# One attention block in a fused layer kernel: pieces of projection and output move to the heads without weighted sums, the wide PSUM bank becomes two, values are packed by 17 columns

## The chip, the cores and the metric

The kernel runs on one core of a Trainium2 chip. The metric is the device time of one execution in microseconds (us). Of the kernel before three runs are known: 3071.4, 3073.12 and 3073.18, with a median of 3073.12 us.

## The reference

Two layers work on `x` of shape (4, 512, 512): four batch elements of 512 rows. Each layer is a mixing block and a feed-forward block, each behind a layer norm, each added to `x` with a tanh gate:

```
x = x + tanh(g_xattn[0]) * mamba(ctx, layernorm(x))
x = x + tanh(g_ffn[0])   * top1_moe(layernorm(x))
x = x + tanh(g_xattn[1]) * attention(layernorm(x), ctx, pos)
x = x + tanh(g_ffn[1])   * top6_moe(layernorm(x))
```

The change touches the third line alone. Per batch element:

```
q = layernorm(x) @ Wq            # 512 rows, 32 heads of 16
k, v = split(ctx @ Wkv)          # ctx has 256 columns
q, k = rope(q, pos), rope(k, pos)
w = softmax(q @ k.T / 4)         # 512 x 512 for each head
out = concat_heads(w @ v) @ Wout + bout
```

## The kernel before

The attention block runs 128 heads in one long pipeline: four batch elements (numbered 0 to 3) of 32 heads, the heads of one element being the slots 0 to 31. A slot has four steps of 128 rows. Every engine walks through the same steps, its work for each written out by the program, and semaphores alone hold the engines together. TensorE, VectorE and ScalarE run their own list strictly in order.

A step of head n does the following. TensorE computes a first score matmul (`first_pass`) for the head six slots ahead, into banks 0 and 1 in turn; VectorE takes its row maxima (`maxima`). TensorE computes a second score matmul (`second_pass`) for head n, with the maxima as two more rows of the operand, into banks 2, 3 and 4 in turn, and ScalarE takes the exponential of it (`probabilities`). Queries and keys come as six bf16 parts from DRAM (`HK`): SyncE loads head n+9 at slot n, stores each finished chunk in the same queue, and moves the maxima of four heads into their operand (`move_max`) at each fourth slot.

Four heads make a group. Their weighted sums (`weighted`: values as weights, 32 columns for each head, probabilities as the moving operand, four column groups of bank 5) run for the group before, at steps 1 and 3 of slots 0 and 1 of four. So slots 0 and 1 of four carry two rounds of weighted sums each, and slots 2 and 3 none. Column 16 of each head's 32 value columns is one, which gives the softmax's denominator.

All the other work of TensorE lies in a plan (`attention_plan`), a table from step to pieces, written out by hand: for the next element the transposes of context rows ("ctx") and of normalised rows ("xn"), eight projection chunks ("y": four of keys in two pieces each, four of queries in four), and the values ("v", four pieces for each half of the heads); for the element before, transposes of the attention's result ("at") and the output projection ("out", sixteen pieces). For each group also a transpose of the maxima ("mt", step 1 of slot 2 of four) and of the sums ("turn", step 3 of the same slot). Projections and output rows go into one wide bank, 6 (`wide_bank`): the next one waits until VectorE has read the last. Everything else goes into one short bank, 7 (`short_bank`), with the same rule.

A projected chunk passes through several engines: ScalarE copies it with its halves swapped (`swapped`, one step after its end), VectorE multiplies by the cosines (`times_cos`, one step after), GpSimd multiplies by the sines and adds, ScalarE takes the high part (`high_part`, seven steps after) and the middle part (`middle_part`, ten steps after), GpSimd subtracts after each, and SyncE stores the parts (`store_parts`). Ahead of the first head stand 32 slots (`FIRST`) in which only element 0's plan runs; behind the last stand some slots (up to `LAST`) for the last output rows (`out_rows`, `residual`).

Of the kernel before, what the change touches and what calls it, by code (L numbers as in the profile page):

```python
# [9 lines left out]
ALU = mybir.AluOpType  # L10
# [1158 lines left out]
def attention_tables(nc, k, a, sb, sem, blk):  # L1169
# [121 lines left out]
def attention_plan():  # L1291


    plan = {}

    def put(base, slot, quarter, *what):
        plan.setdefault(4 * (base + slot) + quarter, []).append(what)

    for b in range(-1, B + 1):
        base = NH * b  # L1300
        if 0 <= b + 1 < B:
            n = b + 1
# [6 lines left out]
            for c, (x, j, at) in enumerate(((0, 0, ((2, 0), (3, 0))), (0, 1, ((3, 2), (4, 1))),  # L1309
# [16 lines left out]

NY = 8
CHUNKS = ((0, 0), (0, 1), (1, 0), (1, 1), (1, 2), (1, 3), (0, 2), (0, 3))
FIRST, LAST = -NH, HEADS + 15


def attention(nc, k, a, sb, sem, blk):

    PS, ident, X = k.PS, k.ident, k.X
    OB, LB, MB = 5, 6, 7
    plan = attention_plan()
    parts = sb("parts", [P, 2, 3, S], a.BF)
    yt, ysw = sb("yt", [P, 2, S]), sb("ysw", [P, 2, S])
# [97 lines left out]
    def _(pe):  # L1436
        PSb = PS[:, MB, :].bitcast(a.BF)
        readers = {"ctx": s.ctxE, "xn": s.xnE, "v": s.v, "at": s.atE, "mt": s.mrE, "turn": s.OO}
        short = {"read": None}
        wide = {"read": ()}  # L1440

        def short_bank(kind, count):

# [18 lines left out]
        def second_pass(n, t):  # L1462
            if n % GH == 0 and t == 0:
                g = n // GH
                pe.wait_ge(s.m[g % 2], 64 * (g // 2 + 1))
            u = TB * n + t
            if u >= 3:
                pe.wait_ge(s.P, u - 2)
            pe.matmul(PS[:, 2 + u % 3, :], a.kqT[0:KROWS + 2, n % KS, 0, t * P:(t + 1) * P], a.kqT[0:KROWS + 2, n % KS, 1, :], start=True, stop=True).then_inc(s.S2, 1)  # L1469

        def weighted(g, t):
            if t == 0:
                pe.wait_ge(s.v, TB * (g // GH + 1))
                if g >= 1:
                    pe.wait_ge(s.OE, g)
            pe.wait_ge(s.P, TB * (GH * g + GH - 1) + t + 1)
            for j in range(GH):
                n = GH * g + j
                last = pe.matmul(PS[j * VW:(j + 1) * VW, OB, :], a.V[:, g // GH % 3, t, n % (NH // 2), :], a.PT[:, n % PSLOT, t, :], start=(t == 0), stop=(t == TB - 1))
            if t == TB - 1:  # L1480
                last.then_inc(s.O, 1)

# [14 lines left out]
        def project(c, x, j, i, n):  # L1497
            b = c // NY
            if i == 0:
                wide_bank((s.t1, c + 1))  # L1500
# [5 lines left out]
            last = pe.matmul(PS[:, LB, :], W[:, i, j * P:(j + 1) * P], rows[:, i, :], start=(i == 0), stop=(i == n - 1))  # L1506
            if i == n - 1:
                last.then_inc(s.Y, 1)

# [14 lines left out]
        def out_rows(b, t, i):  # L1524
            if i == 0:
                pe.wait_ge(s.atE, TB * b + t + 1)
                wide_bank((s.bo, TB * b + t + 1))
            last = pe.matmul(PS[:, LB, :], rowsT[:, i, t * P:(t + 1) * P], a.Wo[:, i, :], start=(i == 0), stop=(i == DC - 1))
            if i == DC - 1:
                last.then_inc(s.op, 1)  # L1530

# [41 lines left out]
    def _(act):  # L1573
        def probabilities(n, t):
            u = TB * n + t
            if t == 0 and n >= PSLOT:
                act.wait_ge(s.O, (n - PSLOT) // GH + 1)
            act.wait_ge(s.S2, u + 1)
            act.activation(a.PT[:, n % PSLOT, t, :], PS[:, 2 + u % 3, :], ACT.Exp, scale=float(HD) ** -0.5).then_inc(s.P, 1)  # L1579

        def ctx_out(b, kd):
            act.wait_ge(s.ctxT, KD * b + kd + 1)
# [6 lines left out]
        def values_out(b, hh, t):  # L1589
            half = 2 * b + hh  # L1590
            act.wait_ge(s.vT, TB * half + t + 1)
            if half >= 3 and t == 0:
                act.wait_ge(s.O, GH * (half - 2))
            act.activation(a.V[:, half % 3, t, :, 0:HD], PS[:, MB, 0:D // 2].rearrange("p (h d) -> p h d", d=HD), ACT.Copy).then_inc(s.v, 1)

        def max_out(g):
            act.wait_ge(s.mT, g + 1)
# [4 lines left out]
        def swapped(c):  # L1602
            act.wait_ge(s.Y, c + 1)
            if c >= 2:
                act.wait_ge(s.y, c - 1)
            H = P // 2
            act.activation(ysw[0:H, c % 2, :], PS[H:P, LB, :], ACT.Copy)
            act.activation(ysw[H:P, c % 2, :], PS[0:H, LB, :], ACT.Copy).then_inc(s.sw, 1)

        def high_part(c):  # L1610
            act.wait_ge(s.y, c + 1)
# [34 lines left out]
    def _(dve):  # L1646
# [37 lines left out]
        def times_cos(c):  # L1684
            dve.wait_ge(s.sw, c + 1)
            dve.wait_ge(s.tab, 16 * (c // NY + 1))
            if c >= 2:
                dve.wait_ge(s.pl, c - 1)
            dve.tensor_tensor(yt[:, c % 2, :], PS[:, LB, :], a.tab[:, 0, :], ALU.mult).then_inc(s.t1, 1)

        def residual(b, t):
            m = TB * b + t
            dve.wait_ge(s.op, m + 1)
            if m >= 1:
                dve.wait_ge(s.res, m)
            dve.tensor_tensor(tmp[:, :], PS[:, LB, :], a.bout[:, :], ALU.add).then_inc(s.bo, 1)
            dve.wait_ge(s.bo, m + 1)
            dve.scalar_tensor_tensor(X[:, m, :], tmp[:, :], k.tg[:, 1:2], X[:, m, :], ALU.mult, ALU.add).then_inc(s.res, 1)

        for n in range(FIRST, LAST):  # L1700
            b, slot = n // NH + 1, n % NH
            for t in range(TB):
# [5 lines left out]
                    sums_out(n // GH - 1)  # L1708
                if n % GH == 3 and t == 1 and 0 <= n // GH - 1 < HEADS // GH:
                    divided(n // GH - 1)  # L1710
                if b < B and (slot, t) in ((13, 0), (13, 2), (14, 2), (15, 0)):
                    normal_rows(b, ((13, 0), (13, 2), (14, 2), (15, 0)).index((slot, t)))
# [448 lines left out]
```

## Time and profile before

The profiled execution took 3075.09 us; its span, from the first to the last instruction, is 3073.5 us.

| What | us |
|---|---|
| TensorE busy, whole kernel | 2386.6 (78%) |
| VectorE busy | 1557.5 (51%) |
| ScalarE busy | 1268.8 (41%) |
| GpSimd busy | 1001.2 (33%) |
| attention, from its first load to the next block | 1198.5 to 1997.6 |
| of it element 0, from its first second score to that of element 1 | 173.8 |
| element 1 | 188.6 |
| element 2 | 184.2 |
| element 3, to the last second score | 127.3 |

Busy time of TensorE is modelled from pipelined matmuls, and a busy engine is not one at its peak. The granted clock of TensorE is given as a share of full speed (2.4 GHz); 0.5 is its lower level. In the timeline a line is one instruction or a merged run of them, and behind it in brackets stands how long the engine had been idle and what ended that.

### The profile page before, as it was taken

What the parts mean: (1) busy time and instruction counts of PE and PEld (TensorE: products, weight loads), DVE (VectorE), ACT (ScalarE), POOL (GpSimd) and SP (SyncE); (2) the same over time, 40 slices, a digit from 0 to 9 for tenths busy, and PEclk for the clock granted to TensorE, in tenths of its full rate; (3) what the DMA queues carried; (4) which work ended last, traced back from release to release, by engine and by line L of the source; (5) the groups of instructions that cost most, each with busy time, mean ns of one, the idle gap of its engine ahead of it and who ended that gap; (6) DMA issues with size and microseconds to landing.
All of it is one profiled execution on the core that took longest, in us unless ns stands there. A gap on an engine that the chain in (4) does not pass through costs nothing. (4 is left out here: it accounts for less than half of the span.)

```text
span 3073.5 us, 38009 instructions
## 1 busy us (share of the span) xinstructions
PE 2386.6 (78%) x11549; PEld 1601.1 (52%) x11550; DVE 1557.5 (51%) x2180; ACT 1268.8 (41%) x2058; POOL 1001.2 (33%) x731
## 2 busy tenths in 40 slices
PE   5777666644999962788988889854439999999996
PEld 2222222533999951323323333253329999999996
DVE  6999999533555544355656657344312222222221
ACT  4666663223555521455546465412213232323232
POOL 3788886120000022413122030007503333333332
PEclk7999998655999985889989899955559999999998
DMA  5022020378655633322212131047977777777644
GB/s 195 15 103 81 29 110 0 112 279 310 224 207 190 227 111 113 114 60 91 76 58 86 43 100 45 11 175 248 374 277 204 188 202 176 186 191 186 145 76 106
DMA packets 198075, 439.73 MB, mean 143 GB/s; under 512 B 24790, under 2 KB 62690, under 8 KB 191768
## 3 DMA queue, kind: packets, MB, share of 16 engines
q1 hardware_dynamic: 166104, 367.27, 35.0%
q0 software_dynamic: 31872, 71.26, 10.8%
q8 instruction: 48, 0.79, 0.1%
q14 instruction: 51, 0.42, 0.0%
HBM read 288.46 MB, written 154.09 MB: 144 GB/s over the span
## 5 line engine op out<-in xcount | busy, mean ns | idle before, releaser
L2007 PE MATMUL PS<-W,xh 128*128 x1792 | 456.3, 327 | 17.6 <-SPq L1950 17.6
L1652 DVE TENSOR_REDUCE mx<-PS 128x1 f32<-128x512 f32 x512 | 341.8, 687 | 223.0 <-PE PS L1460 221.8
L1579 ACT ACTIVATE PT<-PS 128x512 f32<-128x512 f32 x512 | 296.9, 596 | 287.1 <-PE PS L1469 284.4
L361 PE MATMUL PS<-hC,ident 128*128 128x512 f32 x512 | 272.4, 661 | 140.4 <-DVE hC L580 140.4
L1966 POOL DMA_INDIRECT Y<-ob,slots x112 | 177.1, 1582 | 460.7 <-ACT ob L2076 356.2
L2007 PEld LDWEIGHTS PS<-W,xh 128*128 128x128 f32 x1792 | 314.3, 188 | 18.0 <-issue 18.0
L254 POOL TENSOR_TENSOR dB<-Bt,du 128x1024 f32<-128x1024 f32 x128 | 300.3, 2360 | 67.9 <-DVE PS L573 66.1
L573 DVE TENSOR_TENSOR_SCAN PS<-PS,dB 128x1024 f32<-128x1024 f32 x128 | 293.8, 2295 | 27.6 <-ACT PS L486 13.2
L2007 PE MATMUL PS<-W,xl 128*128 x896 | 287.6, 321 | 0.0
L361 PEld LDWEIGHTS PS<-hC,ident 128*128 128x128 f32 x512 | 94.7, 202 | 303.9 <-DVE hC L580 224.0
L2076 ACT ACTIVATE ob<-PS,slots 128x512 f32<-128x512 f32 x112 | 77.2, 689 | 413.9 <-PE PS L2018 213.7
L486 ACT ACTIVATE PS<-dt,A 128x511 f32<-128x511 f32 x256 | 165.7, 683 | 187.1 <-DVE PS L573 186.9
L2018 PE MATMUL PS<-W,hh 128*128 (+1 forms) x672 | 229.3, 395 | 1.5 <-DVE hl L2110 1.5
L2110 DVE TENSOR_TENSOR hl<-PS,hh 128x384 fp32r<-128x384 f32 x112 | 62.4, 558 | 313.5 <-ACT hh L2070 313.5
L1460 PE MATMUL PS<-kqT 96*128 96x512 bf16 x512 | 205.3, 403 | 20.4 <-DVE mx L1652 17.1
L1469 PE MATMUL PS<-kqT 98*128 98x512 bf16 x512 | 203.0, 400 | 4.9 <-DMA kqT<-mrow 4.1
L821 PE MATMUL PS<-ident,rawt 128*128 128x128 f32 (+1 forms) x384 | 91.5, 408 | 136.3 <-DMA rawdt<-in_L_ffn_w_down_dram 90.0
L2106 DVE TENSOR_TENSOR hf<-sg,PS 128x352 f32<-128x352 f32 x112 | 58.4, 521 | 262.5 <-PE PS L2007 262.5
L808 DVE TENSOR_TENSOR turnedt<-PS,turnedt 128x352 fp32r<-128x352 f32 (+2 forms) x176 | 100.0, 569 | 175.9 <-ACT turnedt L798 172.2
L798 ACT ACTIVATE turnedt<-PS 128x352 fp32r<-128x352 f32 (+2 forms) x176 | 87.9, 500 | 223.8 <-PE PS L821 178.3
L2007 PEld LDWEIGHTS PS<-W,xl 128*128 128x128 f32 x896 | 169.3, 189 | 0.0
L987 POOL DMA_DIRECT2D EO<-eo x8 | 5.9, 737 | 470.5 <-DVE eo L1133 470.5
(300 smaller groups left out, 4878.1 us busy)
## 6 DMA issues: line engine op xcount, KB each, us to landing
WX<-turnedt SPq DMA_DIRECT2D x16, 4352.0 KB, 15.2
W<-WX SPq DMA_DIRECT2D x272, 256.0 KB
w<-in_L_ffn_w_dram SPq DMA_DIRECT2D x64, 1024.0 KB, 7.5
HK<-parts SPq DMA_DIRECT2D x192, 128.0 KB, 1.8
kqT<-HK SPq DMA_DIRECT2D x128, 192.0 KB
Bt<-BCD SPq DMA_DIRECT2D x16, 1024.0 KB, 6.5
Ct<-BCD SPq DMA_DIRECT2D x16, 1024.0 KB, 4.4
rawdt<-in_L_ffn_w_down_dram SPq DMA_DIRECT2D x16, 704.0 KB, 17.9
```

The costliest lines, as they stand in the source:

```text
L254: pool.tensor_tensor(dB[:, g % 4], Bt[:, q, h * NP2:(h + 1) * NP2, :], du[:, n % 2:n % 2 + 1, :].to_broadcast([P, NP2, S]), ALU.mult).then ...
L361: last = pe.matmul(PS[:, YB, :], ident[:, :], hC[:, g % 2, j, :], start=False, stop=(r % CB == CB - 1 and j == NP2 - 1))
L486: last = act.activation(PS[:, 2 * (g % 2) + j, 1:S], dt[:, b % 2, c, 1:S], ACT.Exp, scale=A[:, c, st:st + 1])
L573: dve.tensor_tensor_scan(hh, PS[:, 2 * (g % 2):2 * (g % 2) + NP2, :].rearrange("p n t -> p (n t)"), dB[:, g % 4].rearrange("p n t -> p (n ...
L808: dve.tensor_tensor(piece(u, g, True)[2], PS[0:m, banks[(u * TURNS + g) % 2], 0:n], high.bitcast(F32), ALU.subtract).then_inc(s_low, 1)
L1460: pe.matmul(PS[:, u % 2, :], a.kqT[0:KROWS, n % KS, 1, t * P:(t + 1) * P], a.kqT[0:KROWS, n % KS, 0, :], start=True, stop=True).then_inc(s ...
L1469: pe.matmul(PS[:, 2 + u % 3, :], a.kqT[0:KROWS + 2, n % KS, 0, t * P:(t + 1) * P], a.kqT[0:KROWS + 2, n % KS, 1, :], start=True, stop=True ...
L1579: act.activation(a.PT[:, n % PSLOT, t, :], PS[:, 2 + u % 3, :], ACT.Exp, scale=float(HD) ** -0.5).then_inc(s.P, 1)
L1652: dve.tensor_reduce(mx[:, g % 2, t, n % GH:n % GH + 1], PS[:, u % 2, :], AX.X, ALU.max).then_inc(s.mx, 1)
L1966: pool.indirect_dma_start(k.Y, bass.IndirectOffsetOnAxis(ap=slots[:, b, 0:1].bitcast(U32), axis=0), ob[:, b % RING, :], None, bounds_check ...
L2007: last = pe.matmul(PS[:, 1 + 2 * (u % 2) + x, 0:F1], a[:, u % 2, c, :], weight(slot, at + (x * DC + c) * F1, F1), start=(c == 0 and n == 0 ...
L2018: last = pe.matmul(PS[:, 5 + u % 2, :], a[0:m, u % 2, f, :], weight(slot, at + f * D, D, m), start=(f == 0 and n == 0), stop=(f == NF - 1 ...
```

## The change

It has four parts. The plan puts pieces on steps 0, 1 and 2 of slots 2 and 3 of four, three to a slot, and moves the "xn" transposes to slots 16 and 17; the values of half 0 go to slots 2 and 3, those of half 1 to 27, 30 and 31. Bank 4 goes over from the second scores to the projections and output rows, which now alternate between banks 4 and 6 in the order of the plan; each waits for the reader of the use before the last, and a second score waits for the probabilities of two steps back. `times_cos` runs two steps after a chunk's end instead of one. The values are packed by 17 columns; the weights are still 32 columns wide and reach into the next head's columns, and one memset to 1.0 covers the whole tile.

```
+VP = HD + 1
-        pool.memset(a.V[:, :, :, :, HD:], 0.0).then_inc(s_set, 1)
-        pool.wait_ge(s_set, 3)
-        pool.memset(a.V[:, :, :, :, HD:HD + 1], 1.0).then_inc(s_set, 1)
+        pool.memset(a.V[:, :, :, :], 1.0).then_inc(s_set, 1)
...
-                put(base, 14 + t // 2, (0, 2, 2, 3)[t], "xn", n, t)
-                put(base, 24 + t, 2, "v", n, 0, t)
-                put(base, 28 + t, 2 * (t // 3), "v", n, 1, t)
-            for c, (x, j, at) in enumerate(((0, 0, ((2, 0), (3, 0))), (0, 1, ((3, 2), (4, 1))),
-                                            (1, 0, ((16, 0), (16, 2), (17, 0), (17, 2))), (1, 1, ((18, 0), (18, 2), (19, 0), (19, 2))),
-                                            (1, 2, ((20, 0), (20, 2), (21, 0), (21, 2))), (1, 3, ((22, 0), (22, 2), (23, 0), (23, 2))),
-                                            (0, 2, ((24, 0), (25, 0))), (0, 3, ((26, 0), (27, 0))))):
+                put(base, 16 + t // 2, 2 * (t % 2), "xn", n, t)
+                put(base, (2, 3, 3, 3)[t], (2, 1, 2, 3)[t], "v", n, 0, t)
+                put(base, (27, 27, 30, 31)[t], (1, 2, 2, 2)[t], "v", n, 1, t)
+            for c, (x, j, at) in enumerate(((0, 0, ((2, 0), (2, 1))), (0, 1, ((15, 1), (15, 2))),
+                                            (1, 0, ((18, 0), (18, 1), (18, 2), (19, 0))), (1, 1, ((19, 1), (19, 2), (22, 0), (22, 1))),
+                                            (1, 2, ((22, 2), (23, 0), (23, 1), (23, 2))), (1, 3, ((26, 0), (26, 1), (26, 2), (27, 0))),
+                                            (0, 2, ((30, 0), (30, 1))), (0, 3, ((31, 0), (31, 1))))):
...
-                    put(base, 6 + 2 * t + i // 2, 2 * (i % 2), "out", n, t, i)
+                    m = DC * t + i
+                    put(base, (6, 7, 10, 11, 14, 15)[m // 3], m % 3, "out", n, t, i)
...
-FIRST, LAST = -NH, HEADS + 15
+FIRST, LAST = -NH, HEADS + 17
-    OB, LB, MB = 5, 6, 7
+    OB, MB = 5, 7
+    LONG = (4, 6)
...
+    uses = [what[:2] if what[0] == "y" else ("out", TB * what[1] + what[2]) for step in sorted(plan) for what in plan[step]
+            if what[0] in ("y", "out") and last_piece(what)]
+    def long_use(kind, count):
+        return uses.index((kind, count))
+    def long_bank(kind, count):
+        return PS[:, LONG[long_use(kind, count) % 2], :]
...
+        wide = {0: None, 1: None}
-        def wide_bank(*read):
-            for reader in wide["read"]:
-                pe.wait_ge(*reader)
-            wide["read"] = read
+        def wide_bank(u, sem, count):
+            if wide[u % 2]:
+                pe.wait_ge(*wide[u % 2])
+            wide[u % 2] = (sem, count)
...
-            if u >= 3:
-                pe.wait_ge(s.P, u - 2)
-            pe.matmul(PS[:, 2 + u % 3, :], ...
+            if u >= 2:
+                pe.wait_ge(s.P, u - 1)
+            pe.matmul(PS[:, 2 + u % 2, :], ...
...
-                last = pe.matmul(PS[j * VW:(j + 1) * VW, OB, :], a.V[:, g // GH % 3, t, n % (NH // 2), :], ...
+                last = pe.matmul(PS[j * VW:(j + 1) * VW, OB, :], a.V[:, g // GH % 3, t, n % (NH // 2) * VP:n % (NH // 2) * VP + VW], ...
...
-                if b < B and (slot, t) in ((13, 0), (13, 2), (14, 2), (15, 0)):
+                if b < B and (slot, t) in ((15, 0), (15, 2), (16, 2), (17, 0)):
...
-                for kind, *x in finished(TB * n + t - 1):
+                for kind, *x in finished(TB * n + t - 2):
                     if kind == "y":
                         times_cos(x[0])
-                    elif kind == "out":
+                for kind, *x in finished(TB * n + t - 1):
+                    if kind == "out":
                         residual(x[0], x[1])
...
-        a.V, a.PT = sb("V", [P, 3, TB, NH // 2, VW]), sb("PT", [P, PSLOT, TB, S])
+        a.V, a.PT = sb("V", [P, 3, TB, NH // 2 * VP + VW - VP]), sb("PT", [P, PSLOT, TB, S])
```

## Rows read from the trace of the kernel before

**Rows 1.** Stretches of element 1, four heads each: us, engines' busy time, clock

```profile
core 0: us, PE busy (x) PEld busy (x) DVE busy (x) ACT busy (x) POOL busy (x), PEclk, DMA share, GB/s
1464.00:1485.10 21.10, 17.96 (x87) 6.26 (x86) 13.03 (x23) 11.98 (x23) 2.53 (x2) 0.92 0.32 95
1485.10:1506.30 21.20, 19.16 (x99) 7.72 (x98) 14.30 (x23) 14.80 (x28) 7.12 (x6) 0.99 0.21 66
1506.30:1527.00 20.70, 19.81 (x89) 6.75 (x88) 14.68 (x26) 9.84 (x18) 0.00 (x0) 1.00 0.26 78
1527.00:1555.70 28.70, 22.64 (x97) 8.94 (x97) 16.98 (x30) 11.85 (x21) 0.00 (x0) 0.78 0.15 40
1555.70:1581.30 25.60, 23.03 (x89) 7.40 (x88) 12.69 (x22) 11.74 (x21) 3.31 (x3) 0.84 0.07 19
1581.30:1606.10 24.80, 21.67 (x89) 6.97 (x89) 13.69 (x24) 14.43 (x26) 9.70 (x9) 0.93 0.23 75
1606.10:1633.40 27.30, 21.76 (x97) 8.51 (x95) 14.22 (x25) 17.11 (x33) 10.38 (x10) 0.94 0.36 113
1633.40:1652.60 19.20, 16.51 (x89) 6.86 (x89) 12.49 (x22) 11.05 (x22) 5.50 (x5) 1.00 0.38 116
sum 188.60, PE 162.54 PEld 59.41 DVE 112.09 ACT 102.80 POOL 38.54; mean PE 20.32 PEld 7.43 DVE 14.01 ACT 12.85 POOL 4.82
```

**Rows 2.** Same view: heads 20-23 of element 2; heads 4-7, 8-11, 16-19 of element 3

```profile
1767.00:1790.10 23.10, 19.97 (x89) 6.82 (x89) 13.63 (x24) 14.37 (x26) 9.62 (x9) 1.00 0.25 79
...
1851.70:1869.50 17.80, 17.66 (x97) 7.27 (x96) 12.30 (x22) 11.51 (x21) 0.00 (x0) 1.00 0.16 47
1869.50:1890.30 20.80, 19.91 (x89) 6.83 (x89) 14.77 (x26) 9.94 (x18) 0.00 (x0) 1.00 0.14 39
...
1909.90:1924.60 14.70, 13.23 (x73) 3.64 (x73) 11.67 (x22) 9.37 (x17) 0.00 (x0) 1.00 0.20 56
```

**Rows 3.** Timeline of a head with weighted sums and pieces: start, duration, instruction

```profile
1569.18 1.02 PE L1506 MATMUL PS<-rowsT,Wq 128*128 128x512 f32 x2
1570.04 0.38 PE L1460 MATMUL PS<-kqT 96*128 96x512 bf16 x1
...
1570.57 0.16 PEld L1479 LDWEIGHTS PS<-PT,V 128*32 128x32 f32 x8 [0.43 <-issue]
1570.57 1.07 PE L1479 MATMUL PS<-PT,V 128*32 128x512 f32 x8
```

**Rows 4.** Groups of instructions by line: busy us, mean ns, idle before and releaser

```profile
L1652 DVE TENSOR_REDUCE mx<-PS 128x1 f32<-128x512 f32 x512 | 341.8, 687 | 223.0 <-PE PS L1460 221.8
L1579 ACT ACTIVATE PT<-PS 128x512 f32<-128x512 f32 x512 | 296.9, 596 | 287.1 <-PE PS L1469 284.4
...
L1607 ACT ACTIVATE ysw<-PS 64x512 f32<-64x512 f32 x26 | 15.5, 594 | 1.1 <-PE PS L1506 0.5
```

**Rows 5.** Waits in element 1: who waited for whom, us, times, longest

```profile
PE PS L1506 <- DVE yt L1689: 8.2, 5, 2.2
...
PE PS L1514 <- ACT mrow L1600: 1.2, 1, 1.2
...
PE PS L1543 <- ACT V L1594: 1.1, 1, 1.1
```

**Rows 6.** Timeline ahead of the first head, to the first second score

```profile
1232.21 5.62 PE L1506 MATMUL PS<-rowsT,Wq 128*128 128x512 f32 x8 [0.78 <-ACT rowsT L1587]
...
1245.50 1.16 POOL L1433 TENSOR_TENSOR parts<-yt,parts 128x512 bf16<-128x512 f32 x1 [1.86 <-ACT parts L1618]
...
1252.91 1.16 POOL L1433 TENSOR_TENSOR parts<-yt,parts 128x512 bf16<-128x512 f32 x1 [1.79 <-ACT parts L1618]
...
1256.90 1.78 SPq L1395 DMA_DIRECT2D kqT<-HK  x2
...
1290.23 0.39 PE L1469 MATMUL PS<-kqT 98*128 98x512 bf16 x1 [2.73 <-DMA kqT<-mrow]
```

**Rows 7.** Waits in element 3: second scores for probabilities

```profile
PE PS L1469 <- ACT PT L1579: 0.6, 2, 0.3
```

**Rows 8.** Timeline of the last output row

```profile
1991.28 3.67 PE L1528 MATMUL PS<-Wo,rowsT 128*128 128x512 f32 x8 [0.87 <-DVE tmp L1696]
```

More of the change, by code:

```diff
@@ L1439, in _ @@
         short = {"read": None}
-        wide = {"read": ()}
+        wide = {0: None, 1: None}
         def short_bank(kind, count):
@@ L1466, in second_pass @@
             u = TB * n + t
-            if u >= 3:
-                pe.wait_ge(s.P, u - 2)
-            pe.matmul(PS[:, 2 + u % 3, :], a.kqT[0:KROWS + 2, n % KS, 0, t * P:(t + 1) * P], a.kqT[0:KROWS + 2, n % KS, 1, :], start=True, stop=True).then_inc(s.S2, 1)
+            if u >= 2:
+                pe.wait_ge(s.P, u - 1)
+            pe.matmul(PS[:, 2 + u % 2, :], a.kqT[0:KROWS + 2, n % KS, 0, t * P:(t + 1) * P], a.kqT[0:KROWS + 2, n % KS, 1, :], start=True, stop=True).then_inc(s.S2, 1)
         def weighted(g, t):
@@ L1478, in weighted @@
                 n = GH * g + j
-                last = pe.matmul(PS[j * VW:(j + 1) * VW, OB, :], a.V[:, g // GH % 3, t, n % (NH // 2), :], a.PT[:, n % PSLOT, t, :], start=(t == 0), stop=(t == TB - 1))
+                last = pe.matmul(PS[j * VW:(j + 1) * VW, OB, :], a.V[:, g // GH % 3, t, n % (NH // 2) * VP:n % (NH // 2) * VP + VW], a.PT[:, n % PSLOT, t, :], start=(t == 0), stop=(t == TB - 1))
             if t == TB - 1:
@@ L1499, in project @@
             if i == 0:
-                wide_bank((s.t1, c + 1))
+                wide_bank(long_use("y", c), s.t1, c + 1)
                 if x:
@@ L1505, in project @@
             W, rows = (a.Wq, rowsT) if x else (a.Wk, ctxT)
-            last = pe.matmul(PS[:, LB, :], W[:, i, j * P:(j + 1) * P], rows[:, i, :], start=(i == 0), stop=(i == n - 1))
+            last = pe.matmul(long_bank("y", c), W[:, i, j * P:(j + 1) * P], rows[:, i, :], start=(i == 0), stop=(i == n - 1))
             if i == n - 1:
@@ L1526, in out_rows @@
                 pe.wait_ge(s.atE, TB * b + t + 1)
-                wide_bank((s.bo, TB * b + t + 1))
-            last = pe.matmul(PS[:, LB, :], rowsT[:, i, t * P:(t + 1) * P], a.Wo[:, i, :], start=(i == 0), stop=(i == DC - 1))
+                wide_bank(long_use("out", TB * b + t), s.bo, TB * b + t + 1)
+            last = pe.matmul(long_bank("out", TB * b + t), rowsT[:, i, t * P:(t + 1) * P], a.Wo[:, i, :], start=(i == 0), stop=(i == DC - 1))
             if i == DC - 1:
@@ L1578, in probabilities @@
             act.wait_ge(s.S2, u + 1)
-            act.activation(a.PT[:, n % PSLOT, t, :], PS[:, 2 + u % 3, :], ACT.Exp, scale=float(HD) ** -0.5).then_inc(s.P, 1)
+            act.activation(a.PT[:, n % PSLOT, t, :], PS[:, 2 + u % 2, :], ACT.Exp, scale=float(HD) ** -0.5).then_inc(s.P, 1)
         def ctx_out(b, kd):
@@ L1593, in values_out @@
                 act.wait_ge(s.O, GH * (half - 2))
-            act.activation(a.V[:, half % 3, t, :, 0:HD], PS[:, MB, 0:D // 2].rearrange("p (h d) -> p h d", d=HD), ACT.Copy).then_inc(s.v, 1)
+            act.activation(a.V[:, half % 3, t, 0:NH // 2 * VP].rearrange("p (h d) -> p h d", d=VP)[:, :, 0:HD], PS[:, MB, 0:D // 2].rearrange("p (h d) -> p h d", d=HD), ACT.Copy).then_inc(s.v, 1)
         def max_out(g):
@@ L1606, in swapped @@
             H = P // 2
-            act.activation(ysw[0:H, c % 2, :], PS[H:P, LB, :], ACT.Copy)
-            act.activation(ysw[H:P, c % 2, :], PS[0:H, LB, :], ACT.Copy).then_inc(s.sw, 1)
+            act.activation(ysw[0:H, c % 2, :], PS[H:P, LONG[long_use("y", c) % 2], :], ACT.Copy)
+            act.activation(ysw[H:P, c % 2, :], PS[0:H, LONG[long_use("y", c) % 2], :], ACT.Copy).then_inc(s.sw, 1)
         def high_part(c):
@@ L1688, in times_cos @@
                 dve.wait_ge(s.pl, c - 1)
-            dve.tensor_tensor(yt[:, c % 2, :], PS[:, LB, :], a.tab[:, 0, :], ALU.mult).then_inc(s.t1, 1)
+            dve.tensor_tensor(yt[:, c % 2, :], long_bank("y", c), a.tab[:, 0, :], ALU.mult).then_inc(s.t1, 1)
         def residual(b, t):
@@ L1695, in residual @@
                 dve.wait_ge(s.res, m)
-            dve.tensor_tensor(tmp[:, :], PS[:, LB, :], a.bout[:, :], ALU.add).then_inc(s.bo, 1)
+            dve.tensor_tensor(tmp[:, :], long_bank("out", m), a.bout[:, :], ALU.add).then_inc(s.bo, 1)
             dve.wait_ge(s.bo, m + 1)
@@ L1710, in _ @@
                     divided(n // GH - 1)
-                if b < B and (slot, t) in ((13, 0), (13, 2), (14, 2), (15, 0)):
-                    normal_rows(b, ((13, 0), (13, 2), (14, 2), (15, 0)).index((slot, t)))
-                for kind, *x in finished(TB * n + t - 1):
+                if b < B and (slot, t) in ((15, 0), (15, 2), (16, 2), (17, 0)):
+                    normal_rows(b, ((15, 0), (15, 2), (16, 2), (17, 0)).index((slot, t)))
+                for kind, *x in finished(TB * n + t - 2):
                     if kind == "y":
                         times_cos(x[0])
-                    elif kind == "out":
+                for kind, *x in finished(TB * n + t - 1):
+                    if kind == "out":
                         residual(x[0], x[1])
```

## The prediction

> **What bounds the kernel now.** The end of the span is a chain through the expert matmuls at the bottom of the kernel, which the change does not touch. The attention block lies well before it and is closed by a barrier of all engines, so whatever it saves or loses moves everything behind it one for one. I read it in this order: busy time in stretches of four heads, the waits in the same stretches, the timeline of single heads, and then the timeline of the two ends.
>
> The stretches of batch element 1 [rows 1] are the first thing to see: the same sixteen score steps (four heads of four) take 19.2 us in one place and 28.7 in another. Four heads of element 3 without any piece take 14.7 [rows 2]. The difference is what is packed beside them. Two things make it up. TensorE runs its queue in order: a step is two score matmuls, about 0.43 us; a piece of projection or output adds 0.86 (1569.18 to the next score matmul at 1570.04); a round of weighted sums adds 1.07 [rows 3]. Heads 0 and 1 of four hold two such rounds each, so TensorE is full there (2 x 1.07 + 4 x 0.43 = 3.9), while heads 2 and 3 wait for VectorE's maxima, 4 x 0.69 each plus its other work [rows 4]. A piece beside weighted sums costs its full 0.86; beside bare heads it is partly hidden. The second thing is waits in the same queue: a projection that waits for the one wide bank, 8.2 us in five waits of element 1, and users of the short bank on neighbouring steps, 1.1 to 1.2 us each [rows 5]. Where these pile up the granted clock also falls, to 0.78 and 0.84 [rows 1], towards the 1.2 GHz level. So attention is bound by TensorE's order and not by any engine's total: VectorE and ScalarE have room in all rows.
>
> **The pieces.** The new plan has six pieces in each pair of bare heads (2, 3 of four) and none beside weighted sums. What pieces cost in bare heads: element 3's second four heads hold four output pieces, all in bare heads, and four rounds of transposes (an estimate of 0.43 each, four times 128 of the 512 columns of a score matmul at half its rate); they take 17.8 [rows 2]. 14.7 + 4 x 0.86 + 1.7 would be 19.8, so 2.0 us of the pieces vanish in TensorE's slack. Its next four hold eight pieces, four of them beside weighted sums: 14.7 + 8 x 0.86 - 2.0 = 19.6 against 20.8 seen [rows 2], most of the rest being a wait for the output row's bank, which the second bank removes. Six pieces in bare heads: 14.7 + 5.2 - 2.0 = 17.9; I take 18.0 as the base.
>
> To it come the waits of the new order. Values now stand in heads 2, 3, 27, 30 and 31, on steps next to the transposes of maxima and sums, with which they share the short bank; each hand-over between neighbouring steps is 1.1 to 1.2 us [rows 5]. Where a projection ends on the step of the maxima's transpose, ScalarE copies its two halves first, 2 x 0.59 [rows 4], and the hand-over is 2.4. ScalarE's high part also waits for GpSimd, whose chain per chunk is 7.4 us (1245.50 to 1252.91) [rows 6]; chunks 6 and 7 now end four steps apart and 3 and 4 five, some 5 us. With only two banks for the second scores TensorE stands soon after ScalarE: I estimate 2.7 and 1.3 us. Per four heads of element 1:
> - heads 0-3: 18.0 + 0.9 (two context transposes) + 2.7 + hand-overs 2.4 + 1.1 + 1.2 + 1.1 + 1.1 = 28.5, before 21.1
> - 4-7: 18.0 + 1.7 = 19.7, before 21.2
> - 8-11: 18.0, before 20.7
> - 12-15: 18.0, before 28.7 (its transposes of normalised rows leave, and with them the pile on the short bank)
> - 16-19: 18.0 + 1.7 = 19.7, before 25.6
> - 20-23: 18.0 + 1.2 = 19.2, before 24.8
> - 24-27: 18.0 + 1.3 + 1.2 + 1.1 = 21.6, before 27.3
> - 28-31: 18.0 + 2.4 + 1.1 + 0.3 = 21.8, before 19.2
>
> Sum 166.5 against 188.6 [rows 1]. To this comes the clock. Heads 20 to 23 have the same 89 matmuls in elements 1 and 2, 24.8 us at 0.93 and 23.1 at 1.00 [rows 1, 2]: 0.07 of clock costs 1.7 us. Element 1's shortfalls add up to 0.60, some 14 us. The long stands that remain are in heads 0-3 and 28-31, so I keep 4 us, and 3.5 for what I have not listed (the output row's two VectorE instructions, which fall on the step of the division). That is 174 for element 1, 14.6 less. Element 2 takes 184.2 before (table of the profile above) and gains 10.2. Element 0 has no output pieces: its heads 4 to 15 take 14.7, 14.7 and 15.2 instead of 19.7, 18.0 and 18.0, so 163 against 173.8, 10.8 less. Element 3 has only these: 17.7 (with the 2.7 of the chunk before it) + 19.7 + 18.0 + 16.2 (four pieces) + 54.2 for its last sixteen heads, unchanged, + 1 = 126.8 against 127.3. Together 36 us.
>
> **The third bank for the second scores** is given up for the second wide bank. A second score now waits for the probabilities of two steps back, not three. Queued behind it are the first score of the next step, on which VectorE waits, and the pieces. In regular steps this costs nothing: a probability takes 0.6 us and begins about 0.5 after its score, and two steps take at least 2 x 0.69 by the maxima [rows 4]. With three banks the wait reached TensorE for 0.6 us in all of element 3 [rows 7]. Its price is in the 4.0 us per element above; from below nothing, from above the first rival.
>
> **The front end.** Before the first head TensorE runs every projection in order. The first second score comes at 1290.23 [rows 6]. Today chunk 2 starts at 1232.21, because the copies of the turned rows stand behind chunk 1's parts on ScalarE, is finished by GpSimd at 1246.66, and SyncE still stores chunk 3 before it loads head 0 at 1256.90 [rows 6]. In the new order chunk 3's store comes four heads' slots later, and the first scores stand before chunk 5 instead of within chunk 7. The values of half 0 run early, in idle time; they delay chunk 1 by four times 2.4 us, but chunk 2 then waits only for its rows. I put its end at 1236 (now 1237.8), GpSimd's end at 1244, its stores issued in 2.8, landing, head 0 loaded by 1251. From there 24 steps of maxima are 24 x 0.69 = 16.6, with three rotations and hand-overs 21; the maxima's move waits in SyncE's queue behind chunk 5's store, 1251 + 21 = 1272. Second scores from 1273, 17 us earlier. Bounds: 10, if the clock stays low through all projections, and 22, if it does not.
>
> **The back end.** Each of the last output rows waits for the addition of the one before: 3.67 us of matmuls and 0.87 of idle [rows 8], a cadence of 4.55. With two banks the eight matmul records follow each other at 8 x 0.43 = 3.43. Three waits go: 3.4 us. The rotation moves one step later on VectorE, which costs nothing, since it waits for ScalarE's halves anyway.
>
> **Values by 17 columns.** The 32 columns loaded now begin at any multiple of 17, and fifteen of them belong to the next head, in rows of the sum that nobody reads. The eight loads of a round take 0.16 us ahead of the matmuls [rows 3]. No row shows such a start. From below nothing; if they doubled and stood in the path, 128 x 0.16 = 20 us. I take nothing, the row nearest being a load of the same 32 columns. The copy of the values writes the same 256 elements a partition; one memset replaces two on GpSimd, under the tables that other engines still prepare.
>
> **Sum.** 36 + 17 + 3.4 = 56.7. The profiled execution took 3075.09; 3075.1 - 56.7 = 3018.4; it stands 2.0 above the median of the runs, so 3016.
>
> **Rivals.**
> 1. The two-bank ring makes it slower. Place: the second scores' wait, after every ScalarE instruction that is no probability. Per element ScalarE is busy 102.80 us [rows 1], of which 128 x 0.596 = 76.3 are probabilities [rows 4]; the other 26.5 would stand on TensorE's path, 80 us for three elements: 3016 + 80 = 3096. It outweighs the gain once more than 57/80, seven tenths, of that work reaches TensorE. For it: the ring loses a third of its depth. Against: the 0.6 us [rows 7], and four to twelve steps between such instructions. 0.08.
> 2. The heads gain nothing and only the two ends do: 3073.1 - 20.4 = 3053. The hand-overs on the short bank would have to cost 2.4 instead of 1.2, ten per element, and VectorE to stand with them. For it: heads 0-3 and 28-31 do get worse by my own count. Against: the wide waits and the pile in heads 12 to 19 are gone in any case. 0.18.
> 3. The clock. It stands at 1.00 in element 3, where score matmuls change banks all the time, and at 0.78 to 0.84 only where the queue stands [rows 1, 2]. If all 24 groups with pieces ran at 0.84 (now 0.925 on average), 0.085/0.07 x 1.7 = 2.1 us each, 50 us: 3066. The Trainium skill (TensorE: Matmul & The Clock Gate, section "A second HAM failure mode: psum-queue depth-cycling") has a rule for this case and against the change: a TensorE that cycles through PSUM banks and idles a little between groups of matmuls loses time as its clock swings between the two levels. By that rule more bank cycling would mean 3066; the trace agrees only where the idle time is long. 0.06.
> 4. The stalls I listed hide beside VectorE's arrears, and the clock stays up: some 9 us per element less, 2990. 0.06.
>
> **How the numbers follow.** My forecast has 0.62, at 3016. The range takes in rivals 2 and 4: 2990 to 3054; rival 1 and most of 3 lie outside, with part of the forecast's own tails. About 0.2% (6 us) is what a measurement of this kernel can tell from no change. Faster: 0.62 + 0.18 + 0.06 and most of rival 3, 0.90. Same 0.03, slower 0.07.
>
> **What would show it.** Stretches of four heads between 18 and 20 us where pieces stand alone, over 25 in heads 0-3; no TensorE wait for the rotation within the heads; the first second score near 1273; the last output rows 3.4 us apart. Wrong would be: second scores waiting for probabilities by more than 5 us per element, weighted sums' loads visibly longer, or groups of pieces at 20 and above with the clock at 1.00.

## The result, and the profile after

The changed kernel takes 3045.19 us (median of 4 runs, 3044.65 to 3046.67): 0.9911 of the time before, interval 0.9894 to 0.9928. It gains 28 us where 57 were forecast. It lies inside the range, between the forecast and the second rival. The profiled span went from 3073.5 to 3043.7 us.

The first two lines of the page after, and one group of its fifth part (line, engine, instruction, count; busy us, mean ns; idle time before, with its releaser):

```profile
span 3043.7 us, 38007 instructions
...
PE 2380.1 (78%) x11549; PEld 1607.6 (53%) x11550; DVE 1557.4 (51%) x2180; ACT 1266.9 (42%) x2058; POOL 1001.8 (33%) x730
...
L1480 PE MATMUL PS<-kqT 98*128 98x512 bf16 x512 | 201.9, 397 | 18.4 <-ACT PT L1590 16.9
```

The shares say little; the second scores' idle time does say something: 16.9 us of waiting for probabilities over the stage is the idle time that the two-bank ring lets through to TensorE. What such a wait does to the clock is not in it.

Where the time went is read from five marks in the timelines of both kernels. The first second score moved from 1290.2 to 1272.9 (17.3 us gained), the last from 1963.8 to 1934.3, so the heads between them gained 12.2. From there to the next block's first instruction it is 31.3 instead of 33.8 us (2.5), and the untouched rest took 2.2 longer in this execution. 17.3 + 12.2 + 2.5 - 2.2 = 29.8, the difference of the spans. The two ends paid nearly what was forecast; the heads paid 12 of 36.

Element by element (from its first second score to the next element's): 159.6, 186.3, 184.2 and 131.4 us, forecast 163, 174, 174 and 126.8. The stretches of element 1 show where, against [rows 1]. Columns: window and its us, busy time of each engine with its count, granted clock (1.00 is 2.4 GHz), DMA.

```profile
1432.50:1471.60 39.10, 29.58 (x102) 12.05 (x100) 14.00 (x24) 15.73 (x31) 9.66 (x8) 0.67 0.30 93
1471.60:1494.80 23.20, 21.42 (x101) 8.47 (x100) 13.51 (x23) 13.28 (x24) 2.31 (x2) 0.89 0.20 60
1494.80:1512.40 17.60, 17.60 (x85) 6.14 (x84) 13.09 (x24) 8.99 (x16) 0.00 (x0) 1.00 0.15 45
1512.40:1531.70 19.30, 18.12 (x85) 6.13 (x84) 15.24 (x27) 10.50 (x19) 0.00 (x0) 1.00 0.16 44
1531.70:1551.10 19.40, 19.40 (x101) 7.83 (x100) 14.60 (x27) 14.41 (x26) 5.57 (x5) 1.00 0.19 55
1551.10:1570.40 19.30, 17.79 (x85) 6.23 (x85) 13.60 (x23) 11.82 (x22) 6.70 (x6) 1.00 0.35 108
1570.40:1592.90 22.50, 18.77 (x89) 6.92 (x88) 13.48 (x24) 14.28 (x26) 9.68 (x8) 1.00 0.34 105
1592.90:1618.80 25.90, 22.10 (x89) 8.66 (x88) 13.45 (x23) 13.05 (x25) 4.85 (x4) 0.80 0.21 64
sum 186.30, PE 164.77 PEld 62.43 DVE 110.98 ACT 102.06 POOL 38.76; mean PE 20.60 PEld 7.80 DVE 13.87 ACT 12.76 POOL 4.84
```

The five stretches at clock 1.00 are within 1.3 us of their forecasts (18.0, 18.0, 19.7, 19.2, 21.6). The three below 1.00 are not: 39.1 for 28.5, 23.2 for 19.7, 25.9 for 21.8. Heads 0 to 3 and 28 to 31 hold six of the eight values, and heads 4 to 7 follow them; heads 24 to 27 hold the other two, at 1.00.

TensorE's waits in the same window, against [rows 5]: who waited for whom, us, times, longest.

```profile
PE PS L1525 <- ACT mrow L1611: 5.2, 2, 2.6
PE PS L1480 <- ACT PT L1590: 3.4, 2, 2.5
PE PS L1525 <- ACT V L1605: 3.2, 3, 1.1
PE PS L1525 <- DVE at L1686: 2.4, 2, 1.3
...
PE PS L1554 <- ACT V L1605: 2.1, 2, 1.1
PE PS L1554 <- ACT mrow L1611: 1.3, 1, 1.3
PE PS L1532 <- ACT V L1605: 1.1, 1, 1.1
```

The projections' wait for the rotation, 8.2 us before, is gone. Hand-overs on the short bank remain: L1525 is the values, L1554 and L1532 the transposes around them. They are about as long as forecast, 2.6 behind ScalarE's two copies and 1.1 to 1.3 elsewhere, 15.3 us together (14.2 in the prediction's list). Their sum is hardly new: the same view of the kernel before has 13.7 us of them in element 1, none longer than 1.3. New are the two of 2.6 and the places.

What they do to the clock shows in the timeline of heads 30 to 34 (start, us, instruction, idle before and releaser):

```profile
1423.12 1.10 PE L1525 MATMUL PS<-Wv,ctxT 128*128 128x256 f32 x4 [2.61 <-ACT mrow L1611]
...
1425.72 1.08 PE L1554 MATMUL PS<-ident,osb 128*128 128x128 f32 x4 [1.05 <-ACT V L1605]
...
1427.02 0.63 PE L1480 MATMUL PS<-kqT 98*128 98x512 bf16 x1
...
1429.24 0.38 PE L1480 MATMUL PS<-kqT 98*128 98x512 bf16 x1
...
1442.99 0.61 PE L1480 MATMUL PS<-kqT 98*128 98x512 bf16 x1 [2.49 <-ACT PT L1590]
...
1450.57 0.38 PE L1480 MATMUL PS<-kqT 98*128 98x512 bf16 x1
1453.56 2.05 PE L1525 MATMUL PS<-Wv,ctxT 128*128 128x256 f32 x4 [2.61 <-ACT mrow L1611]
...
1457.51 1.09 PE L1554 MATMUL PS<-ident,osb 128*128 128x128 f32 x4 [1.05 <-ACT V L1605]
...
1461.38 2.05 PE L1525 MATMUL PS<-Wv,ctxT 128*128 128x256 f32 x4 [1.07 <-DVE at L1686]
...
1463.64 0.63 PE L1480 MATMUL PS<-kqT 98*128 98x512 bf16 x1
```

A score matmul of 0.38 us takes 0.63 after the waits of 2.61 and 1.05, is back at 0.38 two us later, is slow again after the wait of 2.49, and is back once more by 1450.57. From 1453.56, behind the next wait of 2.61, it stays slow, through every value and hand-over, and the values take 2.05 instead of 1.10. That is the lower of the two levels, 1.2 GHz.

The front end, against [rows 6], in two rows of TensorE's timeline:

```profile
1225.49 13.22 PE L1517 MATMUL PS<-rowsT,Wq 128*128 128x512 f32 x24 [0.78 <-ACT rowsT L1598]
...
1247.79 0.61 PE L1471 MATMUL PS<-kqT 96*128 96x512 bf16 x1 [9.08 <-DMA kqT<-HK]
```

And the last two output rows, against [rows 8], in VectorE's:

```profile
1959.53 0.69 DVE L1707 TENSOR_TENSOR tmp<-PS,bout 128x512 f32<-128x512 f32 x1 [1.95 <-PE PS L1539]
...
1962.96 0.69 DVE L1707 TENSOR_TENSOR tmp<-PS,bout 128x512 f32<-128x512 f32 x1 [1.95 <-PE PS L1539]
```

Three chunks of projections now run in one stretch, and the output rows stand 3.43 us apart.

### The profile page after: what moved, and what is told of

It is laid out like the page before. It is cut to its first block and busy times, and to the rows that moved or that the text cites. A ratio compares the mean times of both kernels' runs of the same rounds, so it can differ in the third digit from the quotient of the medians.

```text
span 3043.7 us, 38007 instructions
## 1 busy us (share of the span) xinstructions
PE 2380.1 (78%) x11549; PEld 1607.6 (53%) x11550; DVE 1557.4 (51%) x2180; ACT 1266.9 (42%) x2058; POOL 1001.8 (33%) x730
## 5 line engine op out<-in xcount | busy, mean ns | idle before, releaser
L573 DVE TENSOR_TENSOR_SCAN PS<-PS,dB 128x1024 f32<-128x1024 f32 x128 | 293.8, 2295 | 27.5 <-ACT PS L486 13.2
L1480 PE MATMUL PS<-kqT 98*128 98x512 bf16 x512 | 201.9, 397 | 18.4 <-ACT PT L1590 16.9
```

The lines of the kernel that those rows point to most:

```text
L573: dve.tensor_tensor_scan(hh, PS[:, 2 * (g % 2):2 * (g % 2) + NP2, :].rearrange("p n t -> p (n t)"), dB[:, g % 4].rearrange("p n t -> p (n ...
L1480: pe.matmul(PS[:, 2 + u % 2, :], a.kqT[0:KROWS + 2, n % KS, 0, t * P:(t + 1) * P], a.kqT[0:KROWS + 2, n % KS, 1, :], start=True, stop=True ...
```

## Experiments

The theory: the new plan puts the values of both halves on neighbouring steps with the transposes that share their bank (heads 27 to 35 of the plan). The chain of hand-overs leaves TensorE idle often enough that the granted clock falls and stays low; the clock, not the waits, is the missing time. The rival: the ring of two second-score banks lets ScalarE's wait for GpSimd (the 2.49 us above) through to TensorE, and that sets off the loss. Every experiment but two starts from the changed kernel. The kernel before took 3073.03 us beside the first four, 3070.82 beside the last four.

**Values apart.** The values go where no user of the short bank stands on the next step; nothing else changes.

```
-                put(base, (2, 3, 3, 3)[t], (2, 1, 2, 3)[t], "v", n, 0, t)
-                put(base, (27, 27, 30, 31)[t], (1, 2, 2, 2)[t], "v", n, 1, t)
+                put(base, (7, 9, 11, 13)[t], (3, 2, 3, 2)[t], "v", n, 0, t)
+                put(base, 19 + 4 * t, 3, "v", n, 1, t)
```

> The changed kernel with the eight value pieces moved to steps where no neighbour uses the short bank (half 0: steps 7.3, 9.2, 11.3, 13.2; half 1: 19.3, 23.3, 27.3, 31.3). Theory (the chain of short-bank hand-overs in heads 27 to 35 leaves TensorE idle so often that its clock falls, and stays low): heads 0-3 of element 1 go from 39.1 us at clock 0.67 to 24-28 at 0.85 or more, heads 28-31 from 25.9 to 22, total 2995 to 3015. Rival (ScalarE's wait for GpSimd at chunk 7, with only two score banks, starts it): heads 0-3 stay above 32 at a clock below 0.8, total 3025 to 3040, by the hand-overs alone.

Measured: 2997.99 us (2997.42 to 3000.53), 0.9757 [0.9741, 0.9773], 47 less than the changed kernel, although the first second score comes 4.4 us later (1277.3). The windows of heads 0 to 3 and 28 to 31 of element 1:

```profile
1426.60:1451.70 25.10, 19.03 (x86) 6.39 (x85) 13.15 (x23) 14.93 (x28) 9.65 (x8) 0.86 0.34 105
1569.70:1590.50 20.80, 18.39 (x85) 6.93 (x86) 13.83 (x23) 12.50 (x24) 6.65 (x6) 0.92 0.33 103
```

39.1 us at 0.67 became 25.1 at 0.86, 25.9 at 0.80 became 20.8 at 0.92. Element 1 takes 163.9 us, ten under my forecast: hand-overs that I had priced as unavoidable are gone too. The ring's wait of 2.49 us in head 1 stands as before, so it is not what held these heads at 0.67. But this kernel moves the hand-overs and the clock together, so it doesn't yet tell which of them cost the time.

**Parts later.** ScalarE's parts that wait for GpSimd come three steps later; the values stay.

```
-                for kind, *x in finished(step - 7):
+                for kind, *x in finished(step - 10):
...
-                for kind, *x in finished(step - 10):
+                for kind, *x in finished(step - 13):
```

> The changed kernel with ScalarE's high and middle part three steps later (10 and 13 steps after a chunk's end), so that ScalarE no longer waits for GpSimd in heads 1 and 25. Theory (hand-overs of the short bank): the wait of 2.5 us in head 1 goes, the clock in heads 0-3 still falls below 0.8, total 3032 to 3042. Rival (that wait starts the fall of the clock): heads 0-3 of element 1 below 30 us at 0.85 or more, total 3005 to 3020.

Measured: 3042.05 us (3039.32 to 3042.78), 0.9897 [0.988, 0.9913], 3 less than the changed kernel. The wait in head 1 is gone (the head takes 4.43 instead of 8.35 us). ScalarE's wait for GpSimd is not gone, against what I had expected: it now lets 1.87 us through in head 2. The clock of heads 0 to 3 still falls:

```profile
1431.80:1467.40 35.60, 26.49 (x101) 11.37 (x100) 13.85 (x24) 15.81 (x31) 9.60 (x8) 0.71 0.33 102
```

```profile
1446.42 0.39 PE L1480 MATMUL PS<-kqT 98*128 98x512 bf16 x1 [1.87 <-ACT PT L1590]
1449.42 2.04 PE L1525 MATMUL PS<-Wv,ctxT 128*128 128x256 f32 x4 [2.61 <-ACT mrow L1611]
```

35.6 us at 0.71 against 39.1 at 0.67. Behind the ring's wait the score matmul still takes 0.39; it is behind the next wait, a hand-over, that the values take 2.04. So the wait in head 1 is not needed for the loss. As heads 0 to 3 keep 2.1 us of waits for probabilities (2.5 in the changed kernel), this run does not show what they would take without any.

**Three score banks.** The plan and the packing of the change stay, but bank 4 goes back to the second scores, with one wide bank and the rotation one step after a chunk's end.

```
-            if u >= 2:
-                pe.wait_ge(s.P, u - 1)
-            pe.matmul(PS[:, 2 + u % 2, :], ...
+            if u >= 3:
+                pe.wait_ge(s.P, u - 2)
+            pe.matmul(PS[:, 2 + u % 3, :], ...
```

> The changed kernel with the bank part undone: one wide bank (6), three banks for the second scores, cosines one step after a chunk's end; the new plan and the packed values stay. Theory: heads 0-3 of element 1 keep a clock below 0.8 and some 36 to 40 us; waits for the wide bank come back where chunks and output rows follow at once (heads 7, 10, 15, 19, 22), 1 to 2 us each, total 3050 to 3070. Rival (the two-bank ring costs the heads): heads 0-3 below 33 us, total below 3040.

Measured: 3083.91 us (3079.48 to 3086.17), 1.0037 [1.0023, 1.005]: slower than the kernel before, and above what either theory expected. Heads 0 to 3 and 20 to 23 of element 1:

```profile
1443.60:1481.20 37.60, 27.86 (x102) 11.41 (x100) 14.33 (x24) 15.72 (x31) 9.65 (x8) 0.72 0.31 97
...
1549.10:1573.80 24.70, 21.34 (x101) 8.42 (x100) 14.07 (x26) 15.03 (x27) 7.39 (x6) 0.93 0.21 65
```

The first row speaks against the rival: with the old ring, where the second scores wait 1.0 us for probabilities in these heads instead of 2.5, they are as bad, 37.6 us at 0.72. The second shows what I had underrated: with three pieces on three steps and one wide bank the waits for it come back (`PE PS L1517 <- DVE yt` 5.3 us and `PE PS L1539 <- DVE tmp` 3.1 in element 1), so the new plan can't do without the second wide bank.

**Banks alone.** The kernel before, its plan unchanged, with the two wide banks, the two-bank ring, the later rotation and the packing.

```
-    OB, LB, MB = 5, 6, 7
+    OB, MB = 5, 7
+    LONG = (4, 6)
```

> The old plan with the new banks and packed values: two wide banks in turn, two banks for the second scores, cosines two steps after. Theory: waits for the wide bank (8.2 us in element 1) go and the clock drops that they brought, some 8 to 12 us an element, plus 3.4 at the end: 3035 to 3055; the first second score stays near 1285 to 1290. Rival (ring of two costs as much as the second wide bank gives): 3065 to 3085.

Measured: 3029.79 us (3029.12 to 3034.62), 0.9864 [0.9847, 0.988]: 43 less than before, better than expected and 15 better than the whole change. The first second score comes at 1282.3, so 7.9 of the front end's 17.3 us come without the new plan. Heads 0 to 3, 12 to 15 and 20 to 23 of element 1:

```profile
1444.00:1461.90 17.90, 16.48 (x87) 5.92 (x85) 12.41 (x23) 11.90 (x23) 0.66 (x1) 1.00 0.36 110
...
1502.60:1530.10 27.50, 22.04 (x97) 8.64 (x96) 16.78 (x30) 11.76 (x21) 0.00 (x0) 0.80 0.15 42
...
1553.40:1572.90 19.50, 19.36 (x89) 6.95 (x88) 13.33 (x24) 14.08 (x26) 9.55 (x9) 1.00 0.30 95
```

With the old plan the pile of heads 12 to 15 stays, 27.5 us at 0.80, but heads 20 to 23 fall from 24.8 (23.1 in element 2, [rows 2]) to 19.5 with no piece moved. The hand-overs on the short bank come to 14.0 us in this element, nearly as much as the 15.3 of the changed kernel, but none is longer than 1.3, and the element takes 173.5 us. The new plan cures heads 12 to 15 and brings its own pile to heads 27 to 35.

**Fill.** The changed kernel, with four idle score matmuls into the free wide bank ahead of each value and two of the transposes, where TensorE stands anyway: forty in each of elements 1 and 2, 120 in all, about 0.22 us each at full clock (two score matmuls in a row take 0.60 us, one 0.38). No wait is taken away.

```
+            for _ in range(FILL):
+                pe.matmul(PS[:, LONG[other], :], a.kqT[0:KROWS, h, 1, 0:P], a.kqT[0:KROWS, h, 0, :], start=True, stop=True)
```

> The changed kernel with work added: before each value piece (and before the transposes of the sums in heads 2 and 30) TensorE does four more score matmuls whose result nobody reads, into the wide bank that is free, ahead of the hand-over's wait; ten places an element, 40 matmuls of 0.215 us, 8.6 us of added work. Theory (not the waits themselves, but the clock that falls because TensorE idles in them makes heads 0-3 and 28-31 long): heads 0-3 of element 1 fall from 39.1 us to 28-33 at a clock of 0.85 or more, total 3005 to 3030 in spite of the work. Rival (the waits and the order cost the time, the clock is only their sign): 0 to 8 us more for each element, total 3045 to 3070.

Measured: 3026.56 us (3025.36 to 3029.36), 0.986 [0.9845, 0.9875]. More work on the engine that waits made the kernel 18.6 us faster. Heads 0 to 3, 4 to 7 and 28 to 31 of element 1:

```profile
1431.50:1462.80 31.30, 25.79 (x122) 10.66 (x120) 13.88 (x24) 15.30 (x30) 9.64 (x8) 0.95 0.37 112
1462.80:1484.20 21.40, 19.61 (x101) 7.99 (x100) 13.52 (x23) 13.28 (x24) 2.31 (x2) 1.00 0.23 72
...
1582.30:1605.00 22.70, 20.64 (x102) 8.05 (x100) 13.45 (x23) 13.58 (x26) 4.83 (x4) 1.00 0.25 74
```

Twenty matmuls more in the first window (x122 for x102), and 7.8 us less, at 0.95 instead of 0.67. Element 1 takes 173.5 us, where 174 was forecast with 4 us of clock. So the clock cost at least 186.3 - 173.5 = 12.8 us there, and 184.2 - 174.9 = 9.3 in element 2, and it is the cause: neither a hand-over nor a piece was moved. The slow matmuls that are left in heads 0 to 3 stand behind the ring's wait of 2.49 us, where no fill was put.

**Values through the wide banks.** The same steps as in the change, but the values take their turn in the two wide banks, so that the hand-overs beside them go.

```
-            short_bank("v", TB * (2 * b + hh) + t + 1)
+            m = TB * (2 * b + hh) + t
+            wide_bank(long_use("v", m), s.v, m + 1)
```

> The changed kernel with the values at the same steps, but through the two wide banks in turn instead of the short bank. Theory (hand-overs of the one short bank): heads 0-3 of element 1 take 24 to 28 us at a clock of 0.85 or more, heads 28-31 21 to 22, total 2995 to 3012. Rival (the value matmuls and their copies on these steps are the cost, whatever the bank): heads 0-3 above 33, total above 3030.

Measured: 2988.62 us (2985.84 to 2989.45), 0.9735 [0.972, 0.9749]. Heads 0 to 3 and 28 to 31 of element 1:

```profile
1420.00:1446.30 26.30, 22.11 (x102) 9.37 (x101) 14.02 (x24) 15.72 (x31) 9.65 (x8) 0.87 0.35 113
...
1563.70:1583.00 19.30, 17.87 (x90) 6.99 (x88) 13.60 (x23) 12.97 (x25) 5.11 (x5) 1.00 0.32 94
```

TensorE's two longest entries in the waits of this element (L1560 is a transpose, L1485 the second scores):

```profile
PE PS L1560 <- ACT mrow L1617: 3.9, 3, 1.3
PE PS L1485 <- ACT PT L1596: 3.7, 3, 2.5
```

Of 15.3 us of hand-overs 3.9 are left (a value's wait of 1.4 us for the rotation has come), and element 1 takes 162.9 us: 10.6 less than with the fill. With the step before it, the 23.4 us between the changed kernel and this one fall into at least 12.8 of clock and at most 10.6 of hand-overs; in element 2 the two are 9.3 and 13.3. The ring's 2.5 us wait is still here, and the clock is 0.87 around it: the rival's wait has a price of its own, in idle time and in clock.

**Packing alone.** The kernel before with the values packed by 17 columns and nothing else.

```
-        a.V, a.PT = sb("V", [P, 3, TB, NH // 2, VW]), sb("PT", [P, PSLOT, TB, S])
+        a.V, a.PT = sb("V", [P, 3, TB, NH // 2 * VP + VW - VP]), sb("PT", [P, PSLOT, TB, S])
```

> The kernel before with the values packed by 17 columns and nothing else. Theory (the start column of a load of 32 costs nothing): 3070 to 3076. Rival (loads that begin at any column take longer in the path): above 3080.

Measured: 3070.23 us (3068.39 to 3074.87), 1.0 [0.9991, 1.0008]. It costs and brings nothing that can be measured.

**Apart and later.** The values apart, ScalarE's parts later, the ends of four projections moved so that none falls on the step of the maxima's transpose, and the output row's addition one step behind the division.

```
+                put(base, (7, 9, 11, 13)[t], (3, 2, 3, 2)[t], "v", n, 0, t)
+                put(base, 19 + 4 * t, 3, "v", n, 1, t)
...
-                                            (0, 2, ((30, 0), (30, 1))), (0, 3, ((31, 0), (31, 1))))):
+                                            (0, 2, ((27, 2), (30, 0))), (0, 3, ((31, 0), (31, 2))))):
...
-                for kind, *x in finished(TB * n + t - 1):
+                for kind, *x in finished(TB * n + t - 2):
                     if kind == "out":
```

> The values apart as before, and also: high and middle parts at 10 and 13 steps; chunks 0, 3, 6 and 7 end at 2.2, 22.0, 30.0 and 31.2, so no chunk ends on the step of the maxima's transpose; the output row's VectorE work two steps after its end, off the step of the division. Theory (each named wait is worth its size, and the rest of the clock drops goes with them): heads 0-3 of element 1 at 18 to 20.5 us, the waits of 2.5 in head 1 and 30 gone, total 2965 to 2982. Rival (the next thing in line takes the time: VectorE or the moves of maxima): 2988 to 3000.

Measured: 2974.84 us (2974.12 to 2975.84), 0.9689 [0.9675, 0.9704]: the fastest of all, 96 less than the kernel before and 70 less than the changed one. Heads 0 to 3, 4 to 7 and 28 to 31 of element 1:

```profile
1423.10:1442.60 19.50, 16.18 (x85) 5.53 (x83) 14.29 (x24) 14.77 (x28) 9.64 (x8) 0.95 0.44 136
1442.60:1465.10 22.50, 22.45 (x104) 9.45 (x105) 12.85 (x22) 12.89 (x23) 2.31 (x2) 0.89 0.32 99
...
1561.80:1580.30 18.50, 16.16 (x83) 5.69 (x83) 13.65 (x23) 12.37 (x24) 6.60 (x6) 1.00 0.34 104
```

Element 1 takes 157.3 us, 29 less than in the changed kernel with the same pieces. Heads 0 to 3, where the second scores' longest wait for probabilities is now 1.1 us instead of 2.5, take 5.6 less than with the values apart alone. In heads 4 to 7 a part of what the rival named has come: behind waits of 1.08 and 0.62 us a second score waits 1.38 us for the move of the maxima, and the clock of these heads is 0.89. Here several edits were made together; what each of them gives was not measured by itself.

## Why the prediction missed

**The step that failed is the clock's 4 us in "The pieces".** I worked out some 14 us of clock loss for element 1 before, and then kept 4, since the long stands "that remain are in heads 0-3 and 28-31". The seam between two elements alone lost about as much as all groups together had lost before. The shortfalls of the eight clocks add up to 0.64 after, against 0.60 before [rows 1]: the loss moved from heads 12 to 27 to heads 28 to 39 (counted on into the next element) and did not shrink. By my own rate, 1.7 us for 0.07, 0.64 is 15.5 us; the fill gave back 12.8 (9.3 in element 2). My own list had put 6.9 us of hand-overs into heads 0 to 3, one behind the other, and I priced the idle time without asking what a chain of it does to the matmuls between.

The sum against the measurement: the heads missed some 24 us. Elements 1 and 2 missed 12.3 and 10.2, of element 1's 12.3 the clock 8.8 (12.8 less the 4 allowed). The rest, 3.5, comes on top of the 3.5 that I allowed for what I had not listed: some 7 by subtraction. The five stretches at full clock hold only 1.6 of it; most stands in the slow ones, and how it divides there between the clock, which cost at least the 12.8, and other things is not shown. Element 3 missed 4.6, element 0 was 3.4 better.

**The pieces themselves** were right: 17.6 to 19.4 us where they stand alone, 22.5 for 21.6 with two values' hand-overs.

**The waits** were right in size: 2.6 for 2.4, 1.1 to 1.3 for 1.1 and 1.2; the ring 3.4 for 4.0 in element 1. In element 0 it is 5.5, 3.9 of it in one wait. In element 3, where [rows 7] had 0.6, the second scores wait 4.4 us, 2.5 of it once in head 1, for the last projection of the element before.

**The unlisted 3.5.** One part of it can be seen. The output row's addition falls on the step of the division, and both are VectorE's; in element 3, heads 12 to 15 take 19.3 us where I had 16.2. The timeline of their last step:

```profile
1874.90 0.25 DVE L1685 RECIPROCAL rden<-PS 128x16 f32<-128x16 f32 x1
...
1875.18 0.42 DVE L1686 TENSOR_TENSOR at<-PS,rden 128x256 f32<-128x256 f32 x1
...
1875.52 0.68 DVE L1707 TENSOR_TENSOR tmp<-PS,bout 128x512 f32<-128x512 f32 x1
1876.24 0.75 DVE L1709 SCALAR_TENSOR_TENSOR X<-tmp,tg,X 128x512 f32<-128x512 f32 x1
1876.91 2.53 DVE L1663 TENSOR_REDUCE mx<-PS 128x1 f32<-128x512 f32 x4
...
1877.74 0.38 PE L1471 MATMUL PS<-kqT 96*128 96x512 bf16 x1 [2.09 <-DVE mx L1663]
```

Four instructions, 2.1 us, stand ahead of the maximum that TensorE waits for, and TensorE stands 2.09. The next four heads, which carry no piece, take 16.2 us at a clock of 0.89 here; behind the same 19.3 they take 14.6 in two of the other kernels (values apart, values through the wide banks), so this fall does not come every time. With the addition one step later (the last experiment, among other edits) heads 12 to 15 take 17.9.

**The front end** came out at 17.3 for 17, by two misses that cancel: head 0 is scored at 1247.79, 3.2 earlier than I put it, and the 24 steps to the first second score take 25.1 us instead of 22. **The back end** gave 2.5 for 3.4: the three waits are gone as predicted (a cadence of 3.43 for 4.55), but from the last second score to the first output row it is now 12.6 us instead of 11.4. **Packing** cost nothing, as taken.

**The rivals.** The second (3053, the heads gain nothing) came nearest in time, but not by its mechanism, hand-overs of 2.4 us and VectorE standing with them. The first, the ring, has its place and a price of 17 us of idle time for the stage, not 80; the clock that falls behind its long waits comes on top and was not measured by itself. Of the third, the clock, I had the right thing in the wrong place: I asked whether changing banks at every matmul would bring it down everywhere, and it stands at 1.00 in five of eight stretches. The Trainium skill's rule (TensorE: Matmul & The Clock Gate, section "A second HAM failure mode: psum-queue depth-cycling") puts the loss down to a TensorE that idles a little between groups of matmuls as it cycles through banks, more than to slower matmuls as such. The trace agrees with the idling: 0.67 to 0.89 where hand-overs follow each other, 1.00 where banks change without a chain of them. The median of the 512 second scores is at full clock here too, 0.38 us, while those behind the hand-overs take 0.63.

The signs listed as "what would show it" came nearly as written (heads 8 to 11 with 17.6 us a little under 18), down to heads 0 to 3 at over 25 us. That sign had no upper end, and the miss is in what lies above it. But two of the signs of being wrong came as well: the second scores wait 5.5 us for probabilities in element 0, and heads 24 to 27 take 22.5 us at a clock of 1.00, where the prediction's own list had 21.6.

## What to carry to other kernels

Before moving work, list the waits of the new order not only by their sum but by their neighbours: waits of 1 to 2.6 us that follow each other closely can cost nearly as much again through the clock (here at least 12.8 and 9.3 in elements 1 and 2, beside some 15 us of waits in each). A change of two parts is to be priced as two: the second bank, with the later rotation, gave 43 us, and the new order as placed took 15 of them back, while the same order with the values out of the way gains another 32 to 41 on top (2998.0 and 2988.6 against 3029.8). Where a chain of waits can't be avoided, an idle matmul in it may pay for itself; taking away the shared buffer pays more (2988.6 against 3026.6 us).

## What was not expected of the hardware

Idle matmuls, 120 in all, shorten the kernel by 18.6 us, as TensorE's granted clock in heads 0 to 3 is 0.95 with them and 0.67 without. And the lower level lasts: after the wait that ends at 1453.56 the score matmuls take 0.63 us up to 1474.61, with further hand-overs of 1.05 to 1.11 between them, where after the waits at 1423.12 and 1425.72 they are back at 0.38 by 1429.24. Nor does every wait bring the clock down: in head 1 of element 3 the score matmul behind a wait of 2.48 us takes 0.39, in head 1 of element 1 behind 2.49 us 0.61. What brings the clock back was not measured.
